# Pairing before the store of t, and a reordered prologue, in a fused convolution and recurrence kernel

**Profile.** One profiled execution on the slowest core, in us unless ns is written; L12 is line 12 of the kernel. 1 busy time (PEld: TensorE's weight loads), 2 busy tenths in 40 slices (PEclk: granted clock), 3 DMA queues, 4 the chain that ended last, 5 costly groups with the idle time before them and its releaser, 6 DMA issues.

```text
span 1229.9 us, 21146 instructions
## 1 busy us (share of the span) xinstructions
PE 1154.0 (94%) x6017; PEld 1090.0 (89%) x6017; DVE 865.9 (70%) x1254; ACT 903.5 (73%) x1825; POOL 754.5 (61%) x690
## 2 busy tenths in 40 slices
PE   5999999999999999999999999999999995999860
PEld 4999999999999999999999999999999994655540
DVE  5476767676767666676667666666676777998768
ACT  3688888888888888888878878787888863776530
POOL 3566666666666666666666666666666651069991
PEclk9999999999999999999999999999999997999985
DMA  9366666766666666668686868686866459849997
GB/s 146 74 127 129 124 135 126 135 132 128 131 128 131 127 130 128 131 129 182 129 183 127 183 128 183 130 182 128 183 130 157 103 107 282 321 151 364 419 392 297
DMA packets 404172, 207.67 MB, mean 169 GB/s; under 512 B 359904, under 2 KB 393600, under 8 KB 402048
## 3 DMA queue, kind: packets, MB, share of 16 engines
q1 hardware_dynamic: 402976, 206.37, 71.4%
q10 hardware_dynamic: 1120, 0.50, 0.2%
HBM read 78.35 MB, written 77.07 MB: 126 GB/s over the span
## 4 chain that ended last, share of the span: by engine, by line
PE 83%; POOL 9%; DVE 3%; issue 2%; DMA 1%; ACT 1%; SPq 0%; POOLq 0%; DVEq 0%
PE bank L539 69%; POOL wxA L845 5%; PE bank L633 3%; POOL wxB L845 2%; PE bank L556 2%; PE bank L564 2%; PE bank L565 2%; PE bank L567 2%; PE bank L566 2%; PE bank L557 2%; DVE wxB L1047 1%; DMA wxB<-t_scratch 1%; POOL extra L845 1%; DMA work<-x 1%; ACT wxA L758 1%
## 5 line engine op out<-in xcount | busy, mean ns | idle before, releaser
L539 PE MATMUL bank<-operands 128*128 128x392 f32 (+2 forms) x4608 | 875.0, 347 | 2.0 <-POOL operands L783 2.0
L539 PEld LDWEIGHTS bank<-operands 128*128 128x128 f32 x4608 | 843.7, 189 | 9.0 <-issue 2.4
L1000 DVE RECIPROCAL extra<-extra 128x392 f32<-128x392 f32 x128 | 332.3, 2596 | 253.2 <-ACT extra L719 253.2
L697 ACT ACTIVATE work<-bank,extra 64x56 f32<-64x56 f32 (+2 forms) x192 | 110.1, 573 | 167.9 <-PE bank L539 167.0
L798 POOL TENSOR_TENSOR operands<-work,operands 128x392 fp32r<-128x392 f32 x128 | 132.5, 1035 | 130.6 <-DVE operands L968 130.6
L798 POOL TENSOR_TENSOR operands<-extra,operands 128x392 fp32r<-128x392 f32 x128 | 132.2, 1033 | 120.3 <-ACT operands L730 120.0
L790 POOL TENSOR_TENSOR operands<-work,operands 128x392 fp32r<-128x392 f32 (+1 forms) x128 | 126.4, 988 | 100.5 <-ACT operands L697 100.5
L810 POOL TENSOR_TENSOR work<-extra 128x392 f32<-128x392 f32 x128 | 123.3, 964 | 31.4 <-DVE extra L1000 30.1
L732 ACT ACTIVATE extra<-bank 64x392 f32<-64x392 f32 x256 | 126.3, 493 | 4.6
L727 ACT ACTIVATE extra<-bank 64x392 f32<-64x392 f32 x256 | 125.5, 490 | 5.1 <-PE bank L567 3.5
L783 POOL TENSOR_TENSOR operands<-work,operands 128x392 fp32r<-128x392 f32 x128 | 120.4, 962 | 12.3 <-ACT operands L681 12.3
(11 more groups left out here) (105 smaller groups left out, 1114.1 us busy)
## 6 DMA issues: line engine op xcount, KB each, us to landing
operands<-operands SPq DMA_DIRECT2D x512, 98.0 KB, 2.2
work<-x SPq DMA_DIRECT2D x64, 392.0 KB, 6.2
t_scratch<-work SPq DMA_DIRECT2D x256, 98.0 KB, 2.7
wx_scratch<-work SPq DMA_DIRECT2D x64, 392.0 KB, 5.8
wxB<-wx_scratch SPq DMA_DIRECT2D x9, 1568.0 KB, 12.6
wxA<-wx_scratch SPq DMA_DIRECT2D x7, 1568.0 KB, 6.8
wxB<-t_scratch SPq DMA_DIRECT2D x14, 784.0 KB, 11.4
wxA<-t_scratch SPq DMA_DIRECT2D x14, 784.0 KB, 9.4
```

The source lines that it names most:

```text
L539: mm = pe.matmul(o[:, a - first:b - first, :], wk[:, n_conv, half, blk, dx, :], src[:, rows, dx:dx + W], start=(n == 0), stop=(n == last))
L697: i = act.activation(dst, src, ACT.Relu, scale=bnc[part, 0:1], bias=bnc[part, 1:2])
L1000: dve.reciprocal(rs_t[:, n, :], sd_t[:, n, :]).then_inc(rs_done, 1)
```

**Timings so far.**

| | before |
|---|---|
| median of 3 runs | 1231.24 us (1229.58 to 1231.34) |
| the profiled execution's own time | 1231.7 us |
| its span in the profile | 1229.9 us |
| busy: PE / DVE / ACT / POOL | 94% / 70% / 73% / 61% |
| mean granted TensorE clock | 0.973 of full speed |
| idle time of PE just before the convolutions (L539), whole span | 2.0 us |

**Reference program.**

```python
x = x + _L0_conv_ref(_gn(x), ...)     # group norm, conv3x3, batch norm, relu, conv3x3, batch norm, + residual, relu
t = _to_tokens(x)                     # (32, 3136, 64)
t = t + _L1_attn_ref(_ln_t(t), k, v)
t = t + _L1_ffn_ref(_ln_t(t), W, V, gamma, beta)
x = _from_tokens(t, x)

def _L1_ffn_ref(x, W, V, gamma, beta):
    Wx = jnp.einsum('bti,hi->bth', x, W)
    flat = Wx.reshape(B * T, H)
    mean, var = jnp.mean(flat, axis=0), jnp.var(flat, axis=0)
    Wx = ((flat - mean) * jax.lax.rsqrt(var + BN_EPS) * gamma + beta).reshape(B, T, H)
    def step(yt, wx_t):
        yt = jax.nn.sigmoid(wx_t + yt @ Vt)
        return (yt, yt)
    _, ys = jax.lax.scan(step, y0, jnp.swapaxes(Wx, 0, 1))
    return jnp.swapaxes(ys, 0, 1)
```

**Change tried.** On the SyncE queue, the four pairing DMAs of a chunk go in front of the two DMAs that store its `t`. In the prologue, the first image is loaded in two halves of rows, those of even rows by SyncE and those of odd rows by ScalarE's queue, with two semaphores of its own; the vectors, one matrix and the values of the attention are loaded before it and the other five matrices behind it. VectorE computes the batch-norm constants before the statistics of the first image and splits the first convolution's weights behind its coefficients; TensorE takes the group variance before the matmul that combines two matrices. ScalarE waits only for the vectors and `eps` before its first square roots. In the last turn, ScalarE takes one root behind the squares and copies of the last chunk (`late`) instead of ahead of them.

```diff
--- before.py
+++ after.py
@@ -202,6 +202,8 @@
 
 
         s_zero = sem("buffers_zeroed")
+        s_vec, s_rest, s_eps = sem("vectors_loaded"), sem("other_matrices_loaded"), sem("eps_written")
+        x0_in = [sem(f"x0_loaded{h}") for h in range(2)]
         s_params, s_vt = sem("parameters_loaded"), sem("recurrent_weights_loaded")
         s_convw = [sem(f"conv_weights_loaded{n}") for n in range(2)]
         s_wsplit = sem("weights_split")
@@ -244,7 +246,7 @@
         t_view = t_dram.rearrange("b c (i r) w -> b r c i w", r=2)
         t_flat, out_flat = (d.rearrange("b c h w -> (b c) (h w)") for d in (t_dram, out))
         wx_flat = wx_dram.rearrange("s p l m i -> (s p) (l m i)")
-        FILLED = 9
+        FILLED = 8
         MATS = 14
         T_LAG, D_LAG, V_LAG, WX_LAG = 1, 2, 3, 4
         ST_LAG = 3
@@ -346,6 +348,11 @@
                 return stage.rearrange("p a n -> p (a n)")
             return slots_of(SLOTS_ALL - 3 + slot if slot < EARLY_T else slot - EARLY_T)
 
+        def half_of_x0(par, h):
+
+            rows = slice(h * PAIRS // 2, (h + 1) * PAIRS // 2)
+            return x_t[halves[par], 0, rows, :], x_view[0, par, :, rows, :]
+
         first_image = (0, slice(gn_slot(0), gn_slot(0) + 1), 1)
 
         block = ctx.enter_context(nc.Block())
@@ -357,7 +364,8 @@
                 for par in range(2):
                     sp.dma_start(x_t[halves[par], slot, :, :], x_view[b, par, :, :, :]).then_inc(x_in[slot], 16)
 
-            load_x(0, 0)
+            for h in range(2):
+                sp.dma_start(half_of_x0(0, h)[0], half_of_x0(0, h)[1]).then_inc(x0_in[h], 16)
             for n in range(2):
                 sp.dma_start(w_f[n], conv_w[n]).then_inc(s_convw[n], 16)
             for b in range(1, UNROLL):
@@ -396,8 +404,8 @@
                     g = it * SLOTS + k
                     if k < SLOTS:
                         sp.wait_ge(t_done, g + 1)
+                        pair_up(it, k)
                         store(t_t, t_view, it, k, t_out)
-                        pair_up(it, k)
                         if k % CPI == CPI - 1 and not last:
                             load_x(it * UNROLL + k // CPI + UNROLL, k // CPI)
                     lag = ST_LAG + 1 if last and k == SLOTS - 1 else ST_LAG
@@ -589,14 +597,15 @@
                         group_var(*pair)
 
             pe.wait_ge(s_zero, FILLED)
-            pe.wait_ge(s_params, 16 * 3)
+            pe.wait_ge(s_params, 16 * 2)
             group_mean(*first_image)
 
             for kv in range(HKV):
                 mm = pe.matmul(psV[:, kv:kv + 1], v_sb[0:KEYS, kv, :], probs[0:KEYS, 0:1], start=True, stop=True)
             mm.then_inc(s_att_ps, 1)
+            group_var(*first_image)
+            pe.wait_ge(s_rest, 16 * 2)
             pe.matmul(psW[:, 0:P], center_f, wt_bd, start=True, stop=True).then_inc(s_wc_ps, 1)
-            group_var(*first_image)
 
             for _ in range(CLOCK_UP):
                 pe.matmul(psE[0:W, 0:CN], h_lo[:, CP, 0:W], h_lo[:, 0:CP, 0:W], start=True, stop=True)
@@ -653,11 +662,16 @@
 
         @block.scalar
         def _(act):
-            for dst, src in ((vec, vecs), (mat, mats[0:6].rearrange("n p m -> p n m")), (v_sb[0:KEYS, :, :], v_keys)):
+            act.dma_start(vec, vecs).then_inc(s_vec, 16)
+            for dst, src in ((group_avg, mats[3]), (v_sb[0:KEYS, :, :], v_keys)):
                 act.dma_start(dst, src).then_inc(s_params, 16)
+            for h in range(2):
+                act.dma_start(half_of_x0(1, h)[0], half_of_x0(1, h)[1]).then_inc(x0_in[h], 16)
+            for n, m in ((0, 3), (4, 6)):
+                act.dma_start(mat[:, n:m, :], mats[n:m].rearrange("n p m -> p n m")).then_inc(s_rest, 16)
             act.dma_start(vt_bd, mats[6]).then_inc(s_vt, 16)
-            act.wait_ge(s_params, 16 * 3)
-            act.wait_ge(s_zero, FILLED)
+            act.wait_ge(s_vec, 16)
+            act.wait_ge(s_eps, 1)
             for n, col in ((0, 3), (1, 7)):
                 act.activation(bnc[:, 4 + n:5 + n], vec[:, col:col + 1], ACT.Sqrt, bias=eps).then_inc(s_bnsd, 1)
 
@@ -696,6 +710,31 @@
                     for dst in (h_f[part, k % 2, a - o + H_AT[c]:b - o + H_AT[c], :], h_hi[part, a:b, 1:1 + W]):
                         i = act.activation(dst, src, ACT.Relu, scale=bnc[part, 0:1], bias=bnc[part, 1:2])
                 i.then_inc(h_h, 1)
+
+            late = SLOTS + D_LAG - 1
+
+            def root(it, k):
+                g = it * SLOTS + k
+                n = (k - V_LAG) % 2
+                act.wait_ge(v_done, g - V_LAG + 1)
+                need(act, rs_done, g - V_LAG - 1)
+                act.activation(sd_t[:, n, :], psV[:, 0:CN], ACT.Sqrt, bias=eps).then_inc(sd_done, 1)
+
+            def squares(it, k):
+                g = it * SLOTS + k
+                n = (k - D_LAG) % 2
+                act.wait_ge(d_done, g - D_LAG + 1)
+                need(act, sq_l, g - D_LAG - 1)
+                need(act, v_done, g - D_LAG - 1)
+                need(act, wx_done, g - D_LAG - 1)
+                for half, bank in zip(halves, (psE, psO)):
+                    i = act.activation(sq_f[half, n, :], bank[half, 0:CN], ACT.Square)
+                i.then_inc(sq_f_done, 1)
+                act.wait_ge(sq_f_done, g - D_LAG + 1)
+                act.activation(sq_hi[:, n, :], sq_f[:, n, :], ACT.Copy).then_inc(sq_h, 1)
+                for half, bank in ((halves[1], psE), (halves[0], psO)):
+                    i = act.activation(u_t[half, n, :], bank[half, 0:CN], ACT.Copy)
+                i.then_inc(u_done, 1)
 
             def turn(it, last):
                 for k in range(SLOTS + (DRAIN if last else 0)):
@@ -712,32 +751,20 @@
                                 prepare(*nxt[:2], j)
                         if k + 1 < SLOTS or not last:
                             evacuate1(it, k + 1)
-                    if began(it, k, V_LAG) and k - V_LAG < SLOTS:
-                        n = (k - V_LAG) % 2
-                        act.wait_ge(v_done, g - V_LAG + 1)
-                        need(act, rs_done, g - V_LAG - 1)
-                        act.activation(sd_t[:, n, :], psV[:, 0:CN], ACT.Sqrt, bias=eps).then_inc(sd_done, 1)
+                    if began(it, k, V_LAG) and k - V_LAG < SLOTS and not (last and k == late):
+                        root(it, k)
                     if began(it, k, D_LAG) and k - D_LAG < SLOTS:
-                        n = (k - D_LAG) % 2
-                        act.wait_ge(d_done, g - D_LAG + 1)
-                        need(act, sq_l, g - D_LAG - 1)
-                        need(act, v_done, g - D_LAG - 1)
-                        need(act, wx_done, g - D_LAG - 1)
-                        for half, bank in zip(halves, (psE, psO)):
-                            i = act.activation(sq_f[half, n, :], bank[half, 0:CN], ACT.Square)
-                        i.then_inc(sq_f_done, 1)
-                        act.wait_ge(sq_f_done, g - D_LAG + 1)
-                        act.activation(sq_hi[:, n, :], sq_f[:, n, :], ACT.Copy).then_inc(sq_h, 1)
-                        for half, bank in ((halves[1], psE), (halves[0], psO)):
-                            i = act.activation(u_t[half, n, :], bank[half, 0:CN], ACT.Copy)
-                        i.then_inc(u_done, 1)
+                        squares(it, k)
+                    if last and k == late:
+                        root(it, k)
                     if c == 1 and k < SLOTS and (pair := gn_pair(it, k, last)):
                         group_sd(*pair)
 
-            act.wait_ge(s_bnc, 8)
             group_sd(*first_image)
+            act.wait_ge(s_zero, FILLED)
             for j in range(CPI):
                 prepare(0, 0, j)
+            act.wait_ge(s_bnc, 8)
             evacuate1(0, 0)
             turns(act, turn)
 
@@ -847,15 +874,19 @@
 
         @block.vector
         def _(dve):
+            dve.memset(eps, EPS).then_inc(s_eps, 1)
             for t in (h_f, probs, before[:, :, 0]):
                 dve.memset(t, 0.0).then_inc(s_zero, 1)
             dve.memset(before[:, :, 1:SEGS + 1], 0.5).then_inc(s_zero, 1)
-            dve.memset(eps, EPS).then_inc(s_zero, 1)
             dve.memset(ones, 1.0)
 
             def group_stats(n, slot, turn_n):
-                dve.wait_ge(x_in[slot], turn_n * 32 + 32)
+                first = isinstance(n, int) and n == 0
+                if not first:
+                    dve.wait_ge(x_in[slot], turn_n * 32 + 32 * (slot > 0))
                 for j in range(CPI):
+                    if first and j % 2 == 0:
+                        dve.wait_ge(x0_in[j // 2], 32)
                     dve.bn_stats(gn_st[:, gn_slot(slot), j, :], x_t[:, slot, j * CP:(j + 1) * CP, :].rearrange(
                         "p i w -> p (i w)")).then_inc(gn_stats, 1)
 
@@ -897,10 +928,6 @@
                                   ALU.subtract).then_inc(s_wsplit, 1)
 
 
-            group_stats(0, 0, 0)
-            group_aggregate(*first_image)
-            split_weights(0)
```

(5 more changed lines are left out.)

**Estimate beforehand.** The prediction took TensorE, busy for 94% of the span, to bound the middle of the kernel. From 1231.24 us, -3.2 for the prologue and +0.1 for the drain gave 1228.1 us, range 1225.8 to 1231.2 us.

**After the run.** Change in run time: +1.0%.

The change makes the kernel slower: 1243.28 us median (1242.29 to 1244.96) against 1231.25 us, a ratio of 1.0101 (95% interval 1.0089 to 1.0113), or 12 us more. The profiled executions differ by 10.6 us (1242.29 and 1231.7 us): that of the changed kernel was its fastest, 1.0 us under its median, and that of the kernel before lay 0.45 us above its own.

What follows compares the result with a forecast made beforehand.

Steps and rivals of the forecast that it cites:

- The middle: Middle of the kernel: the new order of pairing and store brings nothing; the store has most of 16 us to land.
- The prologue: Way to the first convolution: -3.2 us together, with the first convolution near 17.0 us instead of 20.22.
- Statistics were to end near 10.2 us: Prologue: less matrix data ahead of the image and its first half starting alone end the statistics 1.7 us earlier.
- 0.4 us less and not 1.5: Prologue: with weight split and batch-norm constants off the chain, it is shorter by about 1.5 us more.
- The strongest way to a loss in the prediction: Prologue: VectorE waits for ScalarE's square roots; if held until 8.5, statistics end near 12, total 1231.5 to 1234 us.
- The split of the weights: Prologue: splitting the first weights, put behind the coefficients, hides under the preparation of two chunks.
- The drain: End of the stage: last pairs' matmuls about 1.8 us forward, but the root behind squares and copies; +0.1 us.

**Why the prediction was wrong.**

**The main cause.** The change is 12 us slower since it puts the store of `t` behind the pairing, and so in front of the load of `x`, on one queue. The load is then issued 1.3 us later, once for an image, and the pairs behind it come late in two ways. Behind the load's last issue the queue holds whatever comes next: the first pairing's issue ended 2.1 to 3.3 us behind it, at 28 loads. And the last pair, now issued while the load is still under way, took 2.9 us (median) from the end of its issue to its landing, against 2.1 before. Together that is 1.45 us, where the pairs had 1.4 us in the median and 0.13 us at the least; in 14 of the 32 images it costs 0.2 to 1.2 us, and TensorE, the bottleneck, waits. By chunk 123 of 128 this adds up to 10.2 us of the 10.5 us by which the span grew. With store and pairing put back, all else as changed, this loss was 0 and the kernel took 1234.08 us; with only the load moved in front of the store, the loss was 0 too and the kernel took 1232.47 us; with pairing first as the only change, the middle lost 11.7 us and the kernel took 1239.86 us. These runs show that the order of store and load is the cause. That the pair's longer way comes from the load under way beside it is read from the traces: it took 2.9 us with the load still under way, and 2.0 to 2.1 us where the load had landed by then (in the kernel before, in the one with the load moved in front of the store, and in one with the store first in the slot behind a load alone). It was not tried by itself.

**The middle: nothing to gain or lose.** This is the step that failed: the prediction put the effect of the new order on the middle at nothing, and it cost 10.2 us. The prediction argued from TensorE, which was 94% busy and did not wait, and from the store, which has most of 16 us to land. Both were true of the kernel before. It didn't ask what else stands behind the store on the same queue. No idle time in a trace means that the pairs came in time, not by how much, and that was in the trace of the kernel before: behind a load of `x` the last pair landed between 0.13 and 2.19 us ahead of its matmul, in the other slots 2.7 us (median).

**The prologue: -3.2 us, a first convolution near 17.0 us.** Measured: 0.16 us gained by the first chunk, a first convolution at 21.50 us. The statistics ended 3.3 us later than forecast, and from their end to the first convolution it took 7.97 us, against 8.34 before: 0.4 us less and not 1.5. The size failed on three terms.
- Statistics were to end near 10.2 us and ended at 13.53. The strongest way to a loss in the prediction named one reason, square roots held behind ScalarE's loads: the table load began at 8.88 us, the roots were done at 10.65, and the statistics started at 11.56. But with the constants back behind them, the second half of the image still came only at 11.70 us. With fewer bytes of matrices in front of it than before (64 KB of the 384 KB stayed there, so 0.32 MB went and not 0.4), the image split over two queues arrived later. The Trainium skill says in "DMA: Bandwidth & Descriptors", section "Issuing engines are not separate DMA queues", that transfers of all issuing engines run on the same 16 DMA engines and interleave, and that a second issuer saves only issue time. The traces agree: the second half, there at 9.91 us before with all the rest, came at 11.70 us while the weights, on the other queue, were issued by 3.40 us instead of 6.85 us. From 5 to 8 us SyncE's queue, with the weights, moved 0.74 MB and ScalarE's, with the odd rows of the image, 0.09 MB. The odd rows were also issued later, by 3.70 us, where the whole image was issued by 2.53 us before. What each of the two cost was not tried by itself.
- The split of the weights was to hide under the preparation. It ran at the same time as GpSimd's subtractions, and both stretched: VectorE's subtraction over 768 columns from 0.96 to 1.58 us, GpSimd's over 392 from 0.96 to 1.27 us on the mean of three. From the group norm's root to the first convolution it took 5.48 us, against 4.74 before. The Trainium skill has the rule in "SBUF — State Buffer", section "Who interferes with whom": a VectorE instruction with two SBUF inputs contends with a GpSimd instruction that reads SBUF. The lengthened pair agrees with it.
- The loss of 1.28 us at the first convolution was then paid back by the clock: TensorE had idled for 0.97 us instead of 2.01 us before it and ran at 1.00 of its clock instead of 0.66 and 0.50, with 11 matmuls between 22 and 24 us instead of 7. The prediction had no term for it; that the first chunk came out even is luck.

**The drain: +0.1 us.** This step was right in mechanism, and in size to 0.2 us. Pairing first was to bring the last deviations 1.8 us forward (measured 1.6), and the root behind the squares was to give it back; from chunk 123 to chunk 127 the lag behind the kernel before moved by +0.25 us. One row was read of the wrong chunk: the store of 2.17 us stood in front of the pairing of the last chunk but one; the last pairing had a store of 1.33 us in front and waited for the preceding deviations, through which the gain reached it. The halves were also measured apart: the late root without earlier pairs (store first again) cost 1.8 us, earlier pairs without the late root (pairing first as the only change) gave 1.97 us, and with earlier pairs and the load moved in front of the store, taking the root back to its old place brought the kernel from 1232.47 to 1230.62 us.

**Still open.** The profiled executions differ by 10.6 us, the medians by 12.0 us; the other 1.4 us are the places of these two executions among the others of their kernels (1.0 us under the median and 0.45 us above it), and what sets an execution's place was not found. The kernel with store and pairing put back and the one with the load moved took 1.2 and 1.6 us more than their first stages account for. It was not shown what inside the queue holds an issue for 2 to 4 us behind a load of `x`; only that both a store and a pairing are held.

**What to carry to other kernels.**

On a queue that issues transfers of several kinds, an order is judged by the one with the least slack, and by everything that moves behind the transfer that was moved; list the issues of a whole period with their times. A transfer without a deadline is better put behind the large load than in front of it: here it takes the held issue on itself, and the load is under way earlier. An engine without idle time in the trace says nothing on how close its operands come; the landing of the last transfer and the start of its user do, and they are to be read in the slots where the queue is fullest and not on the average of all.

**What the hardware showed beyond expectation.**

- Behind two loads of 392 KB issued within 1.4 to 1.8 us, the next transfers on the queue were held in every order that was tried (28 loads each): a store's two issues ended 2.8 to 4.3 us after the load's last in the kernel before, a pairing's first issue 2.1 to 3.3 us after it in the changed kernel (2.62 us long instead of 0.51 in the image shown).
- A 98 KB copy within SBUF took 2.9 us (median) from the end of its issue to its landing when the load was still under way, and 2.0 to 2.1 us when the load had landed.
- The clock can be worth more than an early start: with 0.97 us of idle time ahead of the first convolution TensorE did 11 matmuls between 22 and 24 us, with 2.01 us it did 7, at a granted clock of 0.50. The length of that idle time doesn't decide it alone: with the load moved in front of the store it was 1.69 us, and TensorE did 11; with pairing first as the only change it was 1.34 us, and TensorE did 7, though that profile shows 1.00 there.
- ScalarE's queue was held behind its loads of the image (two of 196 KB): the next two issues, matrices of 192 and 128 KB, took 4.15 us, where one of 384 KB took 0.45 us before, and the engine's first activation had to wait for them.
